# TensorE's passes of zeros counted for each chunk, in a fused state-space scan and transformer kernel on eight cores

## The chip, the cores and the metric

One Trainium2 chip, all eight of its NeuronCores. The time is that of the slowest core, in microseconds of the device. The batch has four images and each image is computed by two cores, one on the image as it stands and one on the image turned by half a turn; each of them writes half of the tokens. The cores don't talk to each other.

## The reference, cut to what matters

```python
# x: (4, 96, 64, 64).  Layer 0, in patches of 8x8 (L = 64 positions, DN = 192 channels, N = 16 states, K = 4 directions)
xc = silu(depthwise_conv3x3(ln(h) @ in_proj_w)); z = the other half
x_dbl = einsum('bkdl,kcd->bkcl', xs, x_proj_w)          # xs: rows, columns and both reversed
dts, Bs, Cs = x_dbl[:, :, :R], x_dbl[:, :, R:R+N], x_dbl[:, :, R+N:]
delta = softplus(einsum('bkrl,kdr->bkdl', dts, dt_w) + dt_b)
for l in range(L):                                       # for each direction k
    h = h * exp(delta[l] * A) + (delta[l] * u[l]) * B[l]
    y[l] = einsum('bkdn,bkn->bkd', h, C[l])
y = ln(y0 + y1 + y2 + y3 + D * xs) * silu(z) @ out_proj_w
x = x + alpha * (h + y)
# layer 1: a sparse 25x25 depthwise convolution of four channels; layers 2 and 3: linear attention and an 8-bit feed-forward layer
```

## The kernel before

**Tiling.** `space_block` computes layer 0 for one image in 8 chunks (`chunks = 8`), each a row of 8 patches, so T = 512 positions. A chunk is worked in NS = 32 steps, one for each direction k and each of 8 pairs of states. `token_block` follows with the other layers.

**A step.** TensorE's `choose_b` (L444) spreads one row of B over the partitions in the PSUM bank `b_bank`. VectorE multiplies it into `drive` (L794, two instructions) and runs two `tensor_tensor_scan` over it (L807), with `decay` from ScalarE (L623). GpSimd multiplies the states by C (L869). TensorE's `add` (L458) folds the result into `y_a` and `y_b`, three steps later (LAG = 3).

**Order on TensorE.** Every engine runs a main part in each step and then "beside" work, placed by hand in the table `STEPS_OF`. For TensorE step s is: `fill`, `add` of step s - 3, `choose_b` for step s + 1 (which first waits until VectorE has made `drive` of step s), then the beside work of that step. The beside work is for the chunk itself (delta units, `dt`, v from 2 up), for the next chunk (`CONV_A`, `CONV_B`, `RANK`, `PROJ`, the gates, and `dt` 0 and 1), for the one after that (`MEAN`, `VAR`) or for the chunk before (`post`). `run` leaves out what has no chunk: in chunk 0 there is no `post`, in chunk 6 no `MEAN` or `VAR`, and in chunk 7 only `dt` 2 to 5 and `post` are left.

**The passes of zeros.** `fill(n)` (L434) issues n matmuls of a broadcast zero, 128x128 by 128x512 in bf16, that add nothing into `y_a`. How many is in the list `FILL`, worked out once: `OWN` = 10.5 passes is the work of a step itself, `passes` that of each beside piece, and what lacks to `KEEP` = 19 is filled; work over `ROOM` = 22 is carried to the next step. It counts every piece of `STEPS_OF` in every chunk, whether `run` issues it there or not:

```python
FILL = [0, 0, 1, 1, 1, 5, 1, 0, 0, 0, 1, 1, 1, 9, 5, 9, 9, 1, 1, 9, 5, 9, 5, 9, 5, 5, 5, 9, 5, 9, 0, 4]
```

The passes of entry s are issued at the start of step s + 1, ahead of `add`; those of entry 31 at step 0 of the next chunk. Chunk 0 issues none before step 4. There are 988 in all.

Of the kernel before, what the change touches and what calls it, by code (L numbers as in the profile page):

```python
# [42 lines left out]
NS = len(STEPS)  # L43
# [29 lines left out]
MEAN, VAR, CONV_A, CONV_B, RANK, PROJ, GATE_A, GATE_B = range(8)  # L73
USES = 8
TAPS_OF = ((0, 1), (2, 3), (4, 5), (6,), (7, 8)), ((0, 1), (2,), (3, 4), (5, 6), (7, 8))
# [31 lines left out]
PARTS = {engine: sorted(((step, what, n, part) for (what, n), steps in places.items() for part, step in enumerate(steps) if step is not None),  # L107
                        key=lambda place: place[0]) for engine, places in STEPS_OF.items()}

OWN, KEEP, ROOM = 10.5, 19, 22
PASSES = {("prep", RANK): 8, ("prep", PROJ): 8, ("post", 0): 8, ("post", 1): 8, ("post", 2): 16}


def passes(what, n, part):
    return 4 * len(TAPS_OF[n - CONV_A][part]) if what == "prep" and n in (CONV_A, CONV_B) else PASSES.get((what, n), 4)


def fills():  # L120

    left, out = 0, []
    for s in range(NS):
        work = left + OWN + sum(passes(what, n, part) for step, what, n, part in PARTS["tensor"] if step == s)
        out.append(max(0, math.ceil(KEEP - work)))
        left = max(0, work - ROOM)
    return out


FILL = fills()  # L130

START = [("prep", 0, n) for n in (MEAN, VAR, CONV_A, CONV_B, RANK, PROJ)] + [("dt", 0, 0), ("dt", 0, 1)] + [
    ("prep", 0, GATE_A), ("prep", 0, GATE_B), ("prep", 1, MEAN), ("prep", 1, VAR)]

# [1 line left out]
def chunk_of(c, what, n):  # L136

    if what in ("post", "late"):
        return c - 1 - (what == "late")
    if what == "dt":  # L140
        return c + 1 if n < 2 else c
    return c + 2 if n in (MEAN, VAR) else c + 1


def space_block(nc, d, image, chunks):

    with ExitStack() as ctx:
# [78 lines left out]
        work = ps("work", [128, T])  # L226
# [54 lines left out]
        def run(name, main, work_part, start=START):  # L281

            beside = PARTS[name]
            for what, c, n in start:
                for part in range(len(STEPS_OF[name].get((what, n), ()))):
                    work_part(what, c, n, part)
            for c in range(chunks):
                for s in range(NS):
                    main(c, s)
                    for step, what, n, part in beside:  # L290
                        if step == s and 0 <= chunk_of(c, what, n) < chunks:
                            work_part(what, chunk_of(c, what, n), n, part)
            main(chunks, None)
            for step, what, n, part in beside:
                if what == "post":
                    work_part(what, chunks - 1, n, part)
# [105 lines left out]
        def _(pe):  # L402
# [7 lines left out]
            def main(c, s):  # L410
                if s is None:
                    for r in range(NS - LAG, NS):
                        add(c - 1, r)
                    return
                if not (c or s):
                    pe.wait_ge(setup_dve, 10)
                    choose_b(0, 0)
                if s > LAG or (c and s < LAG):
                    fill(FILL[s - 1])
                if s >= LAG:  # L420
                    add(c, s - LAG)
                elif c:
                    add(c - 1, NS + s - LAG)

                if s + 1 < NS:
                    choose_b(c, s + 1)
                elif c + 1 < chunks:
                    choose_b(c + 1, 0)

            def fill(n):  # L430

                nothing = zeros[:, 0:1]
                for _ in range(n):
                    pe.matmul(y_a[:, :], nothing.broadcast_to([128, 128]), nothing.broadcast_to([128, T]), start=False, stop=False,  # L434
                              skip_group_check=True)

            def choose_b(c, s):
                k, n = STEPS[s]
                if s or c:
                    pe.wait_ge(driven, at(c, NS, s))  # L440
                if s == 0:
                    pe.wait_ge(prep_act, at(c, PA, ACT_PROJ))
                ranks = slice(32 * k, 32 * k + 32)
                pe.matmul(b_bank[:, :], sel[ranks, n, :], proj[ranks, c % 2, :], start=True, stop=True).then_inc(b_ready, 1)  # L444

            def add(c, s):

                k, n = STEPS[s]
                if s == 0 and c:
                    pe.wait_ge(post_act, at(c - 1, QA, EVACUATED_A))  # L450
                pe.wait_ge(weighted, at(c, NS, s + 1))

                def fold_into(dst, s, t):
                    src = hs[:, at(c, NS, s) % STATES, t, :]
                    if STEPS[s][0] % 2:
                        src = src.rearrange("p (w j i) -> p w j i", w=NP, j=PS)
                        dst = dst.rearrange("p (w i j) -> p w j i", w=NP, j=PS)
                    return pe.matmul(dst, fold[:, :], src, start=s < 1 + (t == TILES - 1), stop=t < TILES - 1 and s == NS - 1,  # L458
                                     skip_group_check=True)

                if s == SKIP_A:
                    pe.matmul(y_a[:, :], skip_a[:, :], xs[:, c % 2, 0, :], start=False, stop=False, skip_group_check=True)

                if s == SKIP_B:
                    pe.matmul(y_b[0:DB, :], skip_b[:, :], xs[0:DB, c % 2, 2, :], start=False, stop=False, skip_group_check=True)
                for t in range(TILES - 1):
                    fold_into(y_a[t * DB:(t + 1) * DB, :], s, t)

                if s % 2:
                    if s == 1 and c:  # L470
                        pe.wait_ge(post_act, at(c - 1, QA, EVACUATED))
                    for r in (s - 1, s):
                        fold_into(y_b[r % 2 * DB:(r % 2 + 1) * DB, :], r, TILES - 1).then_inc(y_added, 1)
# [96 lines left out]
            def work_part(what, c, n, part):  # L570
# [4 lines left out]
                else:  # L575
                    post(c, n, part)

            run("tensor", main, work_part)

        @block.scalar  # L580
# [942 lines left out]
```

## Time and profile before

| | us |
|---|---|
| median of 3 runs | 1598.47 |
| lowest of them | 1597.48 |
| the profiled execution | 1597.98 |
| its span on the slowest core (core 2) | 1596.2 |
| the fastest core (core 3) | 1584.8 |

On core 2 TensorE is busy for 1410.0 us (88%), VectorE for 1391.8 (87%), GpSimd for 1197.4 (75%) and ScalarE for 938.1 (59%). The span of a core runs from its first to its last instruction; 1.8 us of the profiled execution lie around the longest span. The granted clock of TensorE is shown as a share of 2.4 GHz: 0.5 is its lower level of 1.2 GHz, and 0.918 is the mean of core 2. Steps and chunks are placed in the trace by the scans, two to a step; on core 2 chunk 0 begins with the first scan at 81.6 us and chunk 7 at 1237.3, and the last scan ends at 1400.2.

### The profile page before, as it was taken

The numbers are of one execution on the slowest core, as the hardware profiler recorded it, in microseconds if no ns is written. First come the engines' busy times: TensorE is split into PE (matmuls) and PEld (weight loads), VectorE is DVE, ScalarE is ACT, GpSimd is POOL, SyncE is SP. The second block draws the span as 40 slices with busy tenths as digits, with TensorE's granted clock in tenths as the row PEclk, the third lists the DMA queues.
The fourth block names the chain that finished last, engine by engine and source line by source line (L and its number), as shares of the span: only waits on it lengthen the run. The fifth ranks groups of instructions, "written<-read, shape, count | busy, mean of one in ns | idle before, by whom it ended". The sixth has DMA issues, their size and how long they took to land. (4 is left out here: it accounts for less than half of the span.)

```text
span 1596.2 us, 14221 instructions; the slowest of 8 cores (1584.8 to 1596.2 us)
## 1 busy us (share of the span) xinstructions
PE 1410.0 (88%) x4366; PEld 414.3 (26%) x4366; DVE 1391.8 (87%) x1229; ACT 938.1 (59%) x1457; POOL 1197.4 (75%) x518
## 2 busy tenths in 40 slices
PE   4699999999999999999999999999999788863986
PEld 1122222222222222222222222222222122211432
DVE  2197999999999999999999999999999999914374
ACT  3663675757576657566765676567646554313584
POOL 3067898888888888888888889898988897612252
PEclk9666998999999999999999999999999888966998
DMA  5332332423332433333233323232323332102000
GB/s 148 71 83 64 99 99 77 105 73 113 90 105 74 110 94 91 90 84 111 80 106 86 106 83 106 86 106 85 105 87 105 82 102 79 40 6 56 1 1 20
DMA packets 66118, 132.06 MB, mean 83 GB/s; under 512 B 14517, under 2 KB 15897, under 8 KB 65914
## 3 DMA queue, kind: packets, MB, share of 16 engines
q1 hardware_dynamic: 66042, 131.15, 30.4%
q8 instruction: 35, 0.57, 0.2%
q14 instruction: 41, 0.34, 0.1%
HBM read 76.05 MB, written 4.65 MB: 51 GB/s over the span
## 5 line engine op out<-in xcount | busy, mean ns | idle before, releaser
L869 POOL TENSOR_TENSOR hs<-hs,c_all 128x1536 f32<-128x1536 f32 x256 | 883.2, 3451 | 193.8 <-DVE hs L807 193.8
L807 DVE TENSOR_TENSOR_SCAN hs<-decay,drive 128x1024 f32<-128x1024 f32 (+1 forms) x512 | 867.0, 1733 | 0.1
L623 ACT ACTIVATE decay<-dd,a_neg 128x504 f32<-128x504 f32 x768 | 490.8, 704 | 372.6 <-DVE hs L807 372.3
L794 DVE TENSOR_TENSOR drive<-dd,b_bank 128x1024 f32<-128x1024 f32 (+1 forms) x512 | 460.4, 943 | 35.2 <-PE b_bank L444 35.2
L444 PE MATMUL b_bank<-proj,sel 32*128 32x512 f32 x512 | 300.2, 667 | 85.1 <-DVE drive L794 83.9
L458 PE MATMUL y_a<-hs,fold 128*64 128x512 f32 x1024 | 293.0, 653 | 3.7 <-POOL hs L869 3.3
L434 PE MATMUL y_a<-zeros 128*128 128x512 bf16 x988 | 263.1, 398 | 0.0
L444 PEld LDWEIGHTS b_bank<-proj,sel 32*128 32x128 f32 x512 | 77.5, 189 | 311.8 <-DVE drive L794 252.9
L434 PEld LDWEIGHTS y_a<-zeros 128*128 128x128 bf16 x988 | 90.6, 101 | 232.0 <-issue 159.3
L501 PE MATMUL spare<-pad,w_tap 97*128 97x512 f32 x270 | 150.5, 681 | 0.0
L458 PE MATMUL y_b<-hs,fold 128*64 128x512 f32 x512 | 138.1, 619 | 0.0
L458 PEld LDWEIGHTS y_a<-hs,fold 128*64 128x64 f32 x1024 | 52.9, 141 | 141.3 <-issue 127.5
L501 PEld LDWEIGHTS spare<-pad,w_tap 97*128 97x128 f32 x270 | 48.8, 202 | 93.4 <-issue 93.4
L458 PEld LDWEIGHTS y_b<-hs,fold 128*64 128x64 f32 x512 | 39.1, 146 | 83.1 <-issue 82.6
L887 POOL TENSOR_TENSOR low<-low,ex 128x512 f32<-128x512 f32 x46 | 58.6, 1273 | 1.0
L895 POOL TENSOR_TENSOR stage<-stage,xs 128x512 f32<-128x512 f32 x46 | 58.8, 1279 | 0.0
L892 POOL TENSOR_TENSOR stage<-stage,low 128x512 f32<-128x512 f32 x46 | 58.8, 1278 | 0.0
L889 POOL TENSOR_TENSOR stage<-lg,stage 128x512 f32<-128x512 f32 x46 | 58.7, 1277 | 0.0
L533 PE MATMUL work<-dts,w_dt 32*128 32x512 f32 (+1 forms) x96 | 56.1, 665 | 2.1 <-ACT stage L686 1.2
L635 ACT ACT_TABLE_LOAD x32 | 41.1, 1283 | 23.2 <-PE work L501 12.3
L685 ACT ACTIVATE ex<-work 128x512 f32<-128x512 f32 x48 | 28.3, 590 | 44.6 <-issue 28.1
L1358 POOL TENSOR_TENSOR xa<-xa,tok_rs 96x512 f32<-96x512 f32 x16 | 20.8, 1299 | 44.4 <-ACT tok_rs L1287 44.4
(188 smaller groups left out, 1054.6 us busy)
## 6 DMA issues: line engine op xcount, KB each, us to landing
c_all<-crow_scratch SPq DMA_DIRECT2D x512, 128.0 KB, 3.0
dd<-stage SPq DMA_DIRECT2D x192, 256.0 KB, 4.4
crow_scratch<-proj SPq DMA_DIRECT2D x8, 256.0 KB, 3.3
image<-in_x SPq DMA_DIRECT2D x4, 384.0 KB, 6.0
act_scratch<-hs SPq DMA_DIRECT2D x1, 1536.0 KB, 7.3
hact<-act_scratch SPq DMA_DIRECT2D x8, 192.0 KB, 2.5
hprep<-act_scratch SPq DMA_DIRECT2D x7, 192.0 KB, 3.2
strips<-field_scratch SPq DMA_DIRECT2D x4, 286.0 KB, 5.0
```

Source lines behind the costliest of these rows:

```text
L434: pe.matmul(y_a[:, :], nothing.broadcast_to([128, 128]), nothing.broadcast_to([128, T]), start=False, stop=False, skip_group_check=True)
L444: pe.matmul(b_bank[:, :], sel[ranks, n, :], proj[ranks, c % 2, :], start=True, stop=True).then_inc(b_ready, 1)
L458: return pe.matmul(dst, fold[:, :], src, start=s < 1 + (t == TILES - 1), stop=t < TILES - 1 and s == NS - 1, skip_group_check=True)
L501: i = pe.matmul(bank[:, :], w_tap[:, t, m, :], pad[:, :, m // 3:m // 3 + PS, m % 3:m % 3 + PS], start=m == 0, stop=m == 8)
L623: i = act.activation(dst[:, :, lo:hi], src[:, :, lo:hi], ACT.Exp, scale=a_neg[:, k, t, n:n + 1])
L794: dve.tensor_tensor(drive[:, tiles, :], dd[:, place_no(c, k) % PLACES, tiles, 1, :], b_bank[:, :].rearrange("p (o t) -> p o t", o=1).broad ...
L807: dve.tensor_tensor_scan(dst, dec, drv, 0.0, ALU.mult, ALU.add).then_inc(scan_done, 1)
L869: pool.tensor_tensor(r, r, c_all[:, at(c, NS, s) % CRING, :].rearrange("p (o t) -> p o t", o=1).broadcast_to([128, TILES, T]), ALU.mult).t ...
L887: pool.tensor_tensor(low[:, n % 2, :], low[:, n % 2, :], ex[:, :], ALU.add).then_inc(dt_pool, 1)
L889: pool.tensor_tensor(tile[:, 0, :], lg[:, :], tile[:, 0, :], ALU.add).then_inc(dt_pool, 1)
L892: pool.tensor_tensor(tile[:, 0, :], tile[:, 0, :], low[:, n % 2, :], ALU.add).then_inc(dt_pool, 1)
L895: pool.tensor_tensor(tile[:, 1, :], tile[:, 0, :], xs[:, c % 2, 2 if kind else k % 2, :], ALU.mult).then_inc(dt_pool, 1)
```

## The change

The list `FILL` goes and a function `fills(c, chunks)` of the same arithmetic comes, which counts only the pieces that `run` issues in chunk c. Entry 31 is taken from the chunk before when its passes are issued. Nothing else changes: no wait, no order, no other instruction, and not the three constants.

```diff
-def fills():
+def fills(c, chunks):
     left, out = 0, []
     for s in range(NS):
-        work = left + OWN + sum(passes(what, n, part) for step, what, n, part in PARTS["tensor"] if step == s)
+        work = left + OWN + sum(passes(what, n, part) for step, what, n, part in PARTS["tensor"]
+                                if step == s and 0 <= chunk_of(c, what, n) < chunks)
         out.append(max(0, math.ceil(KEEP - work)))
         left = max(0, work - ROOM)
     return out
-FILL = fills()
...
                 if s > LAG or (c and s < LAG):
-                    fill(FILL[s - 1])
+                    fill(fills(c, chunks)[s - 1] if s else fills(c - 1, chunks)[NS - 1])
```

In chunks 1 to 5 the counts are those of before. Worked out from the tables, with the place where the passes are issued:

| chunk | step: passes before > after |
|---|---|
| 0 | 4: 1 > 5; 7: 1 > 9; 9: 0 > 4; 10: 0 > 1; 11: 1 > 9; 31: 0 > 9 |
| 1 | 0: 4 > 9 |
| 6 | 27: 5 > 9; 29: 5 > 9 |
| 7 | 1: 0 > 5; 2: 0 > 9; 4: 1 > 5; 5: 1 > 9; 8: 0 > 5; 9: 0 > 1; 10: 0 > 9; 12, 13, 18, 19: 1 > 9; 21, 23, 25, 26, 27, 29: 5 > 9 |

That is 144 passes more (39 + 8 + 97, by the entries of chunks 0, 6 and 7): 1132 in all.

## Rows read from the trace of the kernel before

**Rows 1.** The page, part 5, costliest groups of instructions, core 2.

```profile
L807 DVE TENSOR_TENSOR_SCAN hs<-decay,drive 128x1024 f32<-128x1024 f32 (+1 forms) x512 | 867.0, 1733 | 0.1
```

**Rows 2.** In order of time, core 2, chunk 7, steps 13 and 14.

```profile
1304.31 3.38 DVE L807 TENSOR_TENSOR_SCAN hs<-decay,drive 128x1024 f32<-128x1024 f32 x2
...
1306.45 4.02 PE L434 MATMUL y_a<-zeros 128*128 128x512 bf16 x9
...
1309.33 3.38 DVE L807 TENSOR_TENSOR_SCAN hs<-decay,drive 128x1024 f32<-128x1024 f32 x2
...
1313.77 1.26 PE L434 MATMUL y_a<-zeros 128*128 128x512 bf16 x5
1313.87 1.83 DVE L794 TENSOR_TENSOR drive<-dd,b_bank 128x1024 f32<-128x1024 f32 x2 [1.16 <-PE b_bank L444]
```

**Rows 3.** Span and mean granted clock of cores 2, 4 and 6.

```profile
core 2: 1596.2 us, clock 0.918
...
core 4: 1590.5 us, clock 0.921
...
core 6: 1592.5 us, clock 0.918
```

**Rows 4.** VectorE's waits, core 2: from 82.9 to 112 us, then 112 to 257.

```profile
DVE drive L794 <- PE b_bank L444: 3.6, 3, 2.5
...
DVE drive L794 <- PE b_bank L444: 9.9, 3, 4.9
```

**Rows 5.** VectorE's waits from 112 to 257 us: core 4, then core 6.

```profile
DVE drive L794 <- PE b_bank L444: 2.9, 2, 1.6
...
DVE drive L794 <- PE b_bank L444: 5.8, 3, 3.4
```

**Rows 6.** VectorE's waits in chunk 7 (1237 to 1401 us): cores 2, 4, 6.

```profile
DVE drive L794 <- PE b_bank L444: 2.3, 3, 1.2
...
DVE drive L794 <- PE b_bank L444: 2.3, 3, 0.9
...
DVE drive L794 <- PE b_bank L444: 2.2, 3, 0.9
```

**Rows 7.** VectorE's waits from 257 to 1237 us: cores 3, 4, 6.

```profile
DVE drive L794 <- PE b_bank L444: 2.0, 2, 1.4
...
DVE drive L794 <- PE b_bank L444: 11.4, 10, 1.4
...
DVE drive L794 <- PE b_bank L444: 7.4, 5, 4.3
```

**Rows 8.** Busy time by stretch, core 2: chunk 0, then chunk 7.

```profile
81.60:256.50 174.90, 163.48 (x456) 46.06 (x458) 161.33 (x130) 100.36 (x156) 138.59 (x57) 0.82 0.34 87
1237.30:1400.20 162.90, 138.20 (x412) 37.27 (x412) 160.57 (x129) 77.73 (x127) 130.30 (x50) 0.90 0.27 74
```

**Rows 9.** Busy time by stretch, core 2, within chunk 0.

```profile
106.40:120.10 13.70, 12.08 (x43) 3.26 (x39) 12.96 (x12) 11.15 (x17) 7.91 (x3) 1.00 0.59 123
120.10:147.40 27.30, 26.61 (x38) 7.29 (x40) 19.31 (x16) 12.00 (x21) 20.37 (x11) 0.50 0.30 79
250.10:256.90 6.80, 5.27 (x10) 1.46 (x12) 6.80 (x7) 3.73 (x6) 6.45 (x3) 0.52 0.20 66
```

**Rows 10.** In order of time, core 2, chunk 0, steps 4 to 8.

```profile
104.77 0.63 PE L434 MATMUL y_a<-zeros 128*128 128x512 bf16 x1
...
108.88 1.83 DVE L794 TENSOR_TENSOR drive<-dd,b_bank 128x1024 f32<-128x1024 f32 x2 [0.74 <-PE b_bank L444]
...
120.79 2.07 PE L444 MATMUL b_bank<-proj,sel 32*128 32x512 f32 x2 [2.31 <-DVE drive L794]
...
122.79 3.78 PE L501 MATMUL spare<-pad,w_tap 97*128 97x512 f32 x4
...
134.22 1.83 DVE L794 TENSOR_TENSOR drive<-dd,b_bank 128x1024 f32<-128x1024 f32 x2 [4.94 <-PE b_bank L444]
```

**Rows 11.** In order of time, core 7, chunk 5, step 8.

```profile
949.78 1.83 DVE L794 TENSOR_TENSOR drive<-dd,b_bank 128x1024 f32<-128x1024 f32 x2 [4.44 <-PE b_bank L444]
```

More of the change, by code:

```diff
@@ L108 @@
                         key=lambda place: place[0]) for engine, places in STEPS_OF.items()}
[L112 to L117, printed above, removed]
-def fills():
-    left, out = 0, []
-    for s in range(NS):
-        work = left + OWN + sum(passes(what, n, part) for step, what, n, part in PARTS["tensor"] if step == s)
-        out.append(max(0, math.ceil(KEEP - work)))
-        left = max(0, work - ROOM)
-    return out
-FILL = fills()
 START = [("prep", 0, n) for n in (MEAN, VAR, CONV_A, CONV_B, RANK, PROJ)] + [("dt", 0, 0), ("dt", 0, 1)] + [
@@ L142, in chunk_of, with passes @@
     return c + 2 if n in (MEAN, VAR) else c + 1
+OWN, KEEP, ROOM = 10.5, 19, 22
+PASSES = {("prep", RANK): 8, ("prep", PROJ): 8, ("post", 0): 8, ("post", 1): 8, ("post", 2): 16}
+def passes(what, n, part):
+    return 4 * len(TAPS_OF[n - CONV_A][part]) if what == "prep" and n in (CONV_A, CONV_B) else PASSES.get((what, n), 4)
+def fills(c, chunks):
+    left, out = 0, []
+    for s in range(NS):
+        work = left + OWN + sum(passes(what, n, part) for step, what, n, part in PARTS["tensor"]
+                                if step == s and 0 <= chunk_of(c, what, n) < chunks)
+        out.append(max(0, math.ceil(KEEP - work)))
+        left = max(0, work - ROOM)
+    return out
 def space_block(nc, d, image, chunks):
```

## The prediction

> **What bounds the kernel now.** I read the costliest groups first. VectorE's scans are 867.0 us of the span with 0.1 us idle ahead of them [rows 1], and in a step at full clock VectorE does its two scans and two products back to back: from 1304.31 to 1309.33 us is one step, 5.02 us [rows 2]. So VectorE sets the step, and 256 steps of 5.02 are 1285 us of core 2's 1596.2 [rows 3]. What is lost on top is lost where VectorE waits. Its list of waits has a single line, `drive` for `b_bank` of TensorE, and the sums by stretch tell where: on core 2 3.6 us up to 112 us, then 9.9 us in the rest of chunk 0 [rows 4]. The rest of chunk 0 costs core 4 2.9 us and core 6 5.8 [rows 5], chunk 7 costs cores 2, 4 and 6 2.3, 2.3 and 2.2 [rows 6], and the six chunks between cost 2.0 on core 3, 11.4 on core 4 and 7.4 on core 6 [rows 7]. The windows show the state of the clock there: 0.82 in chunk 0 of core 2 and 0.90 in chunk 7 [rows 8]; within chunk 0 it is 1.00 from 106.4 to 120.1 us, 0.50 from 120.1 to 147.4 and 0.52 around the chunk's end [rows 9]. The order in time shows how one becomes the other. TensorE had idled 2.31 us in step 6 before `b_bank` at 120.79; the clock fell to 1.2 GHz; the four convolution passes of step 7 then took 3.78 us and VectorE waited 4.94 us for the next `b_bank` [rows 10]. A low clock alone costs nothing: from 250.1 to 256.9 it was 0.52 and VectorE was busy for all 6.80 us [rows 9]. It costs when TensorE has much to do in that step.
>
> **The change, part by part.** *Passes where nothing waits for them.* The clock decides their price. At full clock five of them take 1.26 us, at 1.2 GHz nine take 4.02 [rows 2] and a single one 0.63 [rows 10]: (4.02 - 0.63) / 8 = 0.42 us each at the low level, some 0.22 at the full one (half of it, and five of these with one tail fit the 1.26). Behind the passes on TensorE stand `add` and `choose_b` of the next step, and for `b_bank` waits VectorE. In step 7 of chunk 0 eight more are 8 x 0.22 = 1.8 us, and they lie in the 2.31 us that TensorE waited for VectorE [rows 10]; the other places are brought from 10.5 or 14.5 passes to 19 or 19.5, some 4.2 us of the 5.02. So at full clock the 144 passes, 32 us of TensorE, cost the path nothing. The cover is that idle time; at 1.2 GHz it is gone and nine passes alone made VectorE wait 1.16 us [rows 2].
>
> *Chunk 0 from step 5.* TensorE's idle time before the fall at 120.1 is filled. I expect the clock to stay up, as it mostly does in the same steps of chunks 1 to 6. Of the 9.9 us on core 2 I don't take all: those chunks, with these very counts, still have 2.0 to 11.4 us of waits for six [rows 7], 0.3 to 1.9 a chunk; I take 1.2. Gain on core 2: 9.9 - 1.2 = 8.7 us; on core 6 5.8 - 1.2 = 4.6; on core 4 2.9 - 1.2 = 1.7 [rows 4, 5].
>
> *Step 4 of chunk 0.* Here the clock is still low from the start of the kernel: the one pass takes 0.63 us and VectorE waits 0.74 for the `b_bank` behind it [rows 10]. Four more at the low level push it by 4 x 0.42 = 1.7 us; if the clock rises when it does now (106.4 on core 2 [rows 9]), some work behind them runs at full clock in exchange. Bounds 0 (a core whose clock is up by then) and 1.7; I take 1.0, nearer the upper end because the 0.74 us of wait say that no slack is left. Loss: 1.0 on cores 2 and 6; 0 on core 4, whose clock was up by then (its share of waits is the smallest).
>
> *Chunk 7.* The 97 passes go where TensorE has nearly nothing. Now 2.3 us are lost in three waits [rows 6], one of them behind nine passes at 1.2 GHz that were there already, after a step that had only one [rows 2]. Filled, the steps before them no longer let the clock fall. Again I leave 1.2 us: gain 1.1 on each core. The bounds are all of the 2.3, and a loss, priced below. Chunks 1 and 6 have 13 more passes in steps that are light; I cost them at nothing, since the low clock there cost nothing [rows 9], between 0 and the 1.2 us of one bad place [rows 2].
>
> *The rest.* The token stage, from the last scan's end at 1400.2 us to the span's end, has no such passes and starts after the same last steps; no change. No wait, DMA or instruction of another engine is touched; SP's and GpSimd's queues keep their order.
>
> *The sum.* Core 2: 1596.2 - 8.7 + 1.0 - 1.1 = 1587.4. Core 6: 1592.5 - 4.6 + 1.0 - 1.1 = 1587.8. Core 4: 1590.5 - 1.7 - 1.1 = 1587.7 [rows 3]. So the worst core changes, and the maximum moves less than core 2 does: the slowest of eight is now 1587.8. With 1.8 us around the span (1597.98 - 1596.2) it is 1589.6. The profiled execution is 0.5 us below the median of the runs; I give 1590, a gain of 8.5 us or 0.5%.
>
> One rule of the notes makes the gain larger. The Trainium skill, "TensorE: Matmul & The Clock Gate", section "Terms", says that the penalty is about the throttled time times (1 - K/N), which is half of it at the low level. This case's trace disagrees: by it the 6.8 us at 0.52 would have cost over 3 us, and nothing was lost [rows 9]. What it would give is the fourth rival.
>
> **The rivals.** *1. Given back.* The clock falls elsewhere. Each core's moments of low clock depend on its timing, and the steps of chunks 1 to 6 cost 11.4 us on core 4 and 2.0 on core 3 [rows 7]. With every core's times shifted, a core like 6 may draw 4's waits: 1587.8 + (11.4 - 7.4) = 1591.8, and with the 4.44 us of one heavy step at low clock, as core 7 has in a chunk whose counts don't change [rows 11], 1596.2: time 1598. For it speaks that fully counted chunks lose this too; against it, that one of these must fall on a core that is slow already. Its middle is 1595.
>
> *2. Slower: the passes become the load.* Where the clock is low in a filled step, TensorE has 19.5 passes' worth at 0.42 us, 8.2 us against VectorE's 5.02, so 3.2 us of loss. It decides from the point at which more than (8.7 + 1.1 - 1.0) / 3.2, some three, of the filled steps of a slow core meet the low level without being the ones that raise it. If the five falls of chunk 7 (its 0.90 is 2 x 0.10 x 162.9 = 33 us of low clock [rows 8]) all come as now, each into a filled step, they cost 5 x 3.2 = 16 instead of 2.3: core 2 ends at 1588.5 + 13.7 = 1602.2, the time is 1604. For it: nine passes at low level are seen to hold `b_bank` back by 1.16 us [rows 2]. Against: there the step before had one pass, and in 120.1 to 147.4 the clock came back once TensorE was busy for 26.61 of 27.30 us [rows 9], so a filled step ends the low stretch by itself.
>
> *3. It doesn't do what it says.* The fall at 120.1 comes anyway, since step 4 to 6 keep their share of waiting, and the eight passes of step 7 lie on top: 8 x 0.42 = 3.4 us more in chunk 0, chunk 7 as forecast: 1598.0 + 3.4 + 1.0 - 1.1 = 1601. Against it stands that chunks 1 to 6 have the same counts from step 4 on and seldom fall in step 7.
>
> *4. Every us of low clock costs half.* All low clock of the two chunks after 112 us would go: 2 x 0.18 x 174.9 = 63 us less 25 before 106.4 in chunk 0, and 33 in chunk 7 [rows 8], half of 71 is 35: 1598 - 35 = 1563. It would need TensorE to be the bound of every step, and VectorE's waits there are 12.2 us in all [rows 4, 6]. They also cap every gain: without the three sums of core 2 (3.6, 9.9, 2.3) it ends at 1580.4.
>
> **How the numbers follow.** Forecast 0.62, 1590, its own range 1585 to 1594. Given back 0.24, at 1595. Passes as load 0.07, at 1604; the fall comes anyway 0.06, at 1601; the last rival 0.01. The range takes in the forecast and most of the first rival, with bounds 1584 (all 9.9 or 5.8 and the 2.2 gone on the slow cores: 1592.5 - 5.8 - 2.2 + 1.8 = 1586, and a lucky draw in between) and 1598: 1584 to 1598. A measurement of this kernel can tell about 2% from no change; that is 1566.5 and 1630.4. Faster by over 2% 0.01 (the fourth rival), within 2% 0.97, slower 0.02 (the second rival in both chunks, with ten or more steps of 3.2 us).
>
> **What the profile after would show.** 1132 passes. In chunk 0 of each core the clock at 1.00 after its first rise up to step 12 or so, and VectorE's waits after 112 us near 1 us instead of 2.8 to 9.9. In step 4 five passes at the low level and a wait of 1.5 to 2.5 us for the `b_bank` behind them. Chunk 7 with a clock above 0.97 and under 1.5 us of waits. The core that ends last is another than core 2, and its waits are mostly those of chunks 1 to 6. What would make it wrong: a fall of the clock between 112 and 160 us in spite of the passes, or nine passes of some 4 us each in chunk 7 with `b_bank` late behind them.

## The result, and the profile after

Twelve runs of each: 1590.6 us in the median after, 1600.1 before; the ratio of the runs is 0.9933, with a 95% interval of 0.9904 to 0.9962. Runs in which the cores of one die were slowed are left out of every ratio and every mean span here, though not of the medians. The profiled execution took 1587.5 us, its slowest core 1585.7. A second measure is steadier than the slowest core: the mean span of the eight cores is 1590.9 us before (23 runs, of the first set of experiments) and 1580.2 after (9 runs), 10.7 us less. The maximum stands 7.7 us over that mean after (standard error 1.0), and 6.0 and 6.9 in the two sets of runs before: whether the slowest core gains less than the mean isn't shown.

Spans and clock of four cores after, against [rows 3]:

```profile
core 0: 1573.1 us, clock 0.944
...
core 2: 1585.7 us, clock 0.937
...
core 4: 1582.7 us, clock 0.939
...
core 6: 1583.3 us, clock 0.937
```

VectorE's waits on core 2, from its first scan to 114 us, in chunks 1 to 6, and in chunk 7 (between 114 us and the end of chunk 0 there is no row at all), against [rows 4, 6]:

```profile
DVE drive L793 <- PE b_bank L443: 5.9, 3, 3.1
...
DVE drive L793 <- PE b_bank L443: 6.5, 5, 1.4
...
DVE drive L793 <- PE b_bank L443: 1.2, 1, 1.2
```

Busy time by stretch on core 2: chunk 0, chunk 7, and the stretch after the clock's first rise in chunk 0 (columns as in [rows 8]: length, busy us of PE, PEld, DVE, ACT and POOL, clock, DMA share, GB/s):

```profile
81.60:248.60 167.00, 161.18 (x499) 47.03 (x499) 160.92 (x129) 100.18 (x156) 138.57 (x57) 0.90 0.38 91
1226.70:1388.30 161.60, 149.76 (x509) 44.37 (x509) 160.34 (x129) 77.63 (x127) 130.43 (x50) 0.97 0.30 76
109.00:164.00 55.00, 51.82 (x166) 15.58 (x163) 52.67 (x43) 35.85 (x55) 45.46 (x19) 1.00 0.42 104
```

Chunk 0 is 167.0 us long where it was 174.9, at a clock of 0.90 instead of 0.82, and from 109 to 164 us the clock is at its full level without a break, where it was at 1.2 GHz for 27.3 us [rows 9]. The order in time in steps 4 to 7 of chunk 0, against [rows 10]:

```profile
104.70 2.34 PE L433 MATMUL y_a<-zeros 128*128 128x512 bf16 x5
...
111.19 1.83 DVE L793 TENSOR_TENSOR drive<-dd,b_bank 128x1024 f32<-128x1024 f32 x2 [3.13 <-PE b_bank L443]
...
119.40 2.14 PE L433 MATMUL y_a<-zeros 128*128 128x512 bf16 x9
...
123.11 1.12 PE L443 MATMUL b_bank<-proj,sel 32*128 32x512 f32 x2 [0.56 <-DVE drive L793]
...
126.50 1.80 DVE L793 TENSOR_TENSOR drive<-dd,b_bank 128x1024 f32<-128x1024 f32 x2
```

The reader sees both halves of the change here. The nine passes of step 7 (one before) take 2.14 us at full clock and leave TensorE 0.56 us of idle time where it had 2.31; the clock stays up, and `drive` at 126.50 waits for nothing. The five of step 4 (one before) take 2.34 us at 1.2 GHz, and `drive` behind them waits 3.13 us instead of 0.74; some 1.0 us of that is the passes, as worked out below.

By stretch, the mean wait of a core for `b_bank` (first scan to 114 us; to the end of chunk 0; chunks 1 to 6; chunk 7) was 3.8, 5.0, 7.5 and 2.4 us in the profiled execution before, and is 4.7, 0.0, 5.8 and 0.3 after, each the mean of the eight cores' sums from the list of waits. It falls by 8.0 us in all; the mean span of the same two executions falls by 8.4, from 1590.3 to 1581.9. So nearly all of the change's gain is VectorE's wait for `b_bank`.

The 1.7 us that chunks 1 to 6 lose lie in chunk 1 alone: it had 2.0 us of waits a core before and has none on any core after, while chunks 2 to 6 have 5.5 before and 5.8 after. VectorE's waits in chunk 1 of core 2 before (257 to 421 us), which has no row after:

```profile
DVE drive L794 <- PE b_bank L444: 2.5, 2, 1.4
```

### The profile page after: what moved, and what is told of

Its sections match the earlier page's. It is cut to its first block and busy times, and to the rows that moved or that the text cites. A ratio compares the mean times of both kernels' runs of the same rounds, so it can differ in the third digit from the quotient of the medians.

```text
span 1585.7 us, 14509 instructions; the slowest of 8 cores (1573.1 to 1585.7 us)
## 1 busy us (share of the span) xinstructions
PE 1415.0 (89%) x4510; PEld 422.0 (27%) x4510; DVE 1391.1 (88%) x1229; ACT 938.3 (59%) x1457; POOL 1197.8 (76%) x518
## 5 line engine op out<-in xcount | busy, mean ns | idle before, releaser
L443 PE MATMUL b_bank<-proj,sel 32*128 32x512 f32 x512 | 293.6, 653 | 68.0 <-DVE drive L793 66.9
L433 PE MATMUL y_a<-zeros 128*128 128x512 bf16 x1132 | 293.6, 394 | 0.0
L457 PE MATMUL y_a<-hs,fold 128*64 128x512 f32 x1024 | 285.3, 637 | 3.6 <-POOL hs L868 3.3
L433 PEld LDWEIGHTS y_a<-zeros 128*128 128x128 bf16 x1132 | 103.6, 101 | 248.8 <-issue 161.3
L500 PE MATMUL spare<-pad,w_tap 97*128 97x512 f32 x270 | 146.5, 665 | 0.0
L886 POOL TENSOR_TENSOR low<-low,ex 128x512 f32<-128x512 f32 x46 | 58.6, 1274 | 1.0
L634 ACT ACT_TABLE_LOAD x32 | 41.1, 1283 | 23.9 <-PE work L500 11.9
L1353 POOL TENSOR_TENSOR x<-xf,tok_rs 96x512 fp8e5<-96x512 f32 x12 | 15.9, 1329 | 50.5 <-ACT tok_rs L1286 50.5
```

The costliest lines, as they stand in the source:

```text
L500: i = pe.matmul(bank[:, :], w_tap[:, t, m, :], pad[:, :, m // 3:m // 3 + PS, m % 3:m % 3 + PS], start=m == 0, stop=m == 8)
L886: pool.tensor_tensor(low[:, n % 2, :], low[:, n % 2, :], ex[:, :], ALU.add).then_inc(dt_pool, 1)
```

## Experiments

All are compared with the kernel before, run on the same chip in turn. The first four experiments go with the first set of runs before, the last four with the second. The mean span is that of the eight cores, with the standard error:

| run | time, median, us | ratio to before, interval | mean span, us | mean clock |
|---|---|---|---|---|
| before (first set) | 1598.3 | | 1590.9 ± 0.3 | 0.921 |
| before (second set) | 1599.5 | | 1590.5 ± 0.4 | 0.921 |
| after | 1590.6 | 0.9933, 0.9904 to 0.9962 | 1580.2 ± 0.8 | 0.940 |
| e1_chunk0 | 1592.4 | 0.9955, 0.9939 to 0.9972 | 1583.4 ± 0.7 | 0.930 |
| e2_last | 1598.4 | 0.9991, 0.9981 to 1.0 | 1589.0 ± 0.7 | 0.931 |
| e3_none | 1655.8 | 1.0348, 1.0326 to 1.037 | 1649.6 ± 2.1 | 0.790 |
| e4_step4 | 1592.4 | 0.9959, 0.9939 to 0.9979 | 1580.8 ± 0.7 | 0.939 |
| e5_keep20 | 1586.5 | 0.9924, 0.9899 to 0.995 | 1580.0 ± 0.7 | 0.948 |
| e6_keep22 | 1624.8 | 1.0164, 1.0147 to 1.0181 | 1620.5 ± 0.2 | 0.958 |
| e7_warm | 1582.2 | 0.9897, 0.9879 to 0.9916 | 1572.2 ± 0.9 | 0.952 |
| e8_warm_keep20 | 1575.4 | 0.9854, 0.9838 to 0.9871 | 1570.9 ± 0.5 | 0.960 |

The changed kernel was timed in a set of its own, so between it and an experiment differences of a few us of mean span are only indicative.

**One half of the change: chunk 0 alone.**

```diff
-fill(fills(c, chunks)[s - 1] if s else fills(c - 1, chunks)[NS - 1])
+fill((fills(c, chunks) if c == 0 else fills(1, chunks))[s - 1] if s
+     else (fills(0, chunks) if c == 1 else fills(1, chunks))[NS - 1])
```

> Only the counts of chunk 0 (and of its last step, issued at step 0 of chunk 1) are the new ones; chunks 6 and 7 keep those of before, so 39 of the 144 passes are added. Theory (the clock's fall at step 7 of chunk 0 is what the change takes away): nearly all of the gain is here, 1598 to 1600 before becomes 1591 to 1593 and the mean span of the eight cores falls by 4 to 5 us; no core waits over 1 us for b_bank between 112 and 257 us. Rival (the gain comes from chunk 7, whose clock is low longest): 1597 to 1599, and the mean span moves by under 2 us.

1592.4 us, and the mean span falls by 7.5. Of the eight cores six have no wait for `b_bank` between 114 us and the end of chunk 0, and two have one of 1.2 us, where none over 1 was expected. Core 2 is still the slowest, at 1591.6, and its rows say why: 11.4 us in chunks 1 to 6 and the old 2.3 in chunk 7.

```profile
DVE drive L793 <- PE b_bank L443: 11.4, 10, 1.4
...
DVE drive L793 <- PE b_bank L443: 2.3, 3, 0.9
```

The core means fell by more than expected (7.5 against 4 to 5). The part that was not in the sum is in chunks 1 to 6, which have their old counts but for the nine passes instead of four at step 0 of chunk 1: they wait 3.9 us a core in this execution, 7.5 before. Chunk 1 waits 0.4 of it, 2.0 before.

**The other half: chunks 6 and 7 alone.**

```diff
+fill((fills(c, chunks) if c >= 6 else fills(1, chunks))[s - 1] if s
+     else (fills(c - 1, chunks) if c == 7 else fills(1, chunks))[NS - 1])
```

> Only the counts of chunks 6 and 7 are the new ones, 105 passes; chunk 0 keeps those of before. Theory: VectorE's waits of 2.2 to 3.0 us in chunk 7 shrink below 1.3 on each core, the mean span falls by about 2 us, the time is 1596 to 1598. Rival (passes in light steps are a load once the clock is low): waits in chunk 7 grow past 3 us and the time is 1600 or more.

1598.4 us, 0.9991 (0.9981 to 1.0), not to be told apart from before by the time; the mean span falls by 1.9 us. In chunk 7 five cores wait for nothing and three for 0.9 to 1.2 us; before, each waited 2.2 to 3.0. The slowest core of the profiled execution, core 5, has 4.7 us in chunk 0 after 114 us, as before, 11.9 in chunks 1 to 6 and 1.2 in chunk 7:

```profile
DVE drive L793 <- PE b_bank L443: 4.7, 2, 3.5
...
DVE drive L793 <- PE b_bank L443: 11.9, 9, 4.5
...
DVE drive L793 <- PE b_bank L443: 1.2, 1, 1.2
```

Chunk 1 still has 1.7 us of waits a core here. So 105 of the 144 passes bring a fifth of the gain. The rival had the passes as a load there; they aren't one. The two halves' gains in mean span, 7.5 and 1.9, come to 9.4 of the whole change's 10.7.

**No passes at all.**

```diff
-fill(fills(c, chunks)[s - 1] if s else fills(c - 1, chunks)[NS - 1])
+fill(0)
```

> No pass of zeros anywhere (988 less than before). Theory (the passes hold the clock up, and low clock costs only in steps where TensorE has much to do): the mean clock falls from 0.92 to under 0.75 and the chunks lengthen by 10 to 35 us each, since some 12 of 32 steps hold 18 passes' worth of work, 7.9 us at 1.2 GHz against 5.02: time 1680 to 1880. Rival (every us of low clock costs half): the loss is half of all the low time, and steps without beside work lengthen as well. Rival (the passes themselves are the load): no slower than before.

1655.8 us: slower, as the theory has it, but by 57 us and not by 80 to 280, and the clock is at 0.790, not under 0.75. Chunks 1 to 6 cost 64.5 us of waits a core, 10.7 a chunk. On core 2 chunks with 14.3 us (chunks 2, 4, 6) and with 5.7 (3, 5) take turns; one of the heavier kind waits 6.0 us in step 8 and 3.7 to 3.9 in step 9. Chunk 3, of the lighter kind, by stretch (the whole; two steps at the low level without a wait; steps 7 and 8), and the two `drive` that wait longest in it or just ahead of it:

```profile
603.60:771.50 167.90, 146.32 (x370) 36.64 (x370) 162.24 (x131) 105.30 (x164) 141.01 (x59) 0.84 0.37 91
751.40:761.50 10.10, 9.90 (x18) 2.25 (x18) 10.10 (x10) 5.12 (x9) 8.84 (x4) 0.55 0.77 169
638.80:653.40 14.60, 14.60 (x24) 3.61 (x22) 10.12 (x10) 9.66 (x17) 13.57 (x7) 0.61 0.18 47
```

```profile
601.91 1.83 DVE L793 TENSOR_TENSOR drive<-dd,b_bank 128x1024 f32<-128x1024 f32 x2 [3.35 <-PE b_bank L443]
...
651.66 1.83 DVE L793 TENSOR_TENSOR drive<-dd,b_bank 128x1024 f32<-128x1024 f32 x2 [4.48 <-PE b_bank L443]
```

From 751.4 to 761.5 the clock is 0.55, so mostly at the low level, and VectorE is busy for all 10.10 us of these two steps. In steps 7 and 8, with the convolution's passes and two other pieces, VectorE is busy for 10.12 of 14.60 us and TensorE for all of them. My estimate took all 12 steps with beside work at the low level. In the trace TensorE is busy without a break once it has more work than VectorE, and its clock rises within the next step or two, so few steps of a chunk pay: of the 64.5 us, 56 lie in steps 8, 9 and 31. This settles the prediction's fourth rival. By the mean clock a core spends 2 x 0.210 x 1649.6 = 693 us at the low level and 2 x 0.079 x 1590.9 = 251 in the kernel before; half of the difference would be 221 us, and the mean span grew by 59.

**The four passes of step 4 undone.**

```diff
+fill(1 if not c and s == LAG + 1 else fills(c, chunks)[s - 1] if s else fills(c - 1, chunks)[NS - 1])
```

> The changed kernel, but step 4 of chunk 0 keeps its one pass of before where the change issues five. Theory (these four run at 1.2 GHz right ahead of a b_bank that VectorE waits for): VectorE's waits up to 115 us shrink by 0.4 to 1.2 us on cores whose clock rises after 106 us, the mean span falls by about 0.8 us against the changed kernel, time 1590 to 1591, not to be told apart by the time. Rival (without them the clock falls again in steps 5 to 8): waits of 3 us and more return at step 8 and the mean span is 3 us longer than with the whole change.

Inconclusive in time: 1592.4 us, its interval 0.9939 to 0.9979 overlaps that of the change, and the mean span is 1580.8 against 1580.2. In the waits the sign is the theory's. Core 2 again has the 3.6 us of before up to 114 us instead of 5.9, and the mean of eight cores is 4.3 against 4.7; much of core 2's difference is the moment at which its clock rises, 106.5 here and 109.4 after the change (see below). The rival is out: no core waits more than 1.2 us between 114 us and the end of chunk 0, so the four passes of step 4 are not what keeps the clock up there.

```profile
DVE drive L793 <- PE b_bank L443: 3.6, 3, 2.5
```

**A few more passes everywhere.**

```diff
-OWN, KEEP, ROOM = 10.5, 19, 22
+OWN, KEEP, ROOM = 10.5, 20.5, 22
```

> The changed kernel with KEEP at 20.5 instead of 19: 1364 passes instead of 1132, one or two more in nearly every filled step of all chunks, and 1 or 2 in steps that had none. Theory (the waits left in chunks 1 to 6 come from falls of the clock after steps in which TensorE still idles 0.8 to 0.9 us): the clock rises from 0.937 to 0.96 or more, the waits of chunks 1 to 6, on average 6 us a core, shrink to under 3, and the time is 1584 to 1587. Rival (passes are a load where the clock falls all the same): the falls stay and each costs one or two passes of 0.42 us more in every step it meets, time 1591 to 1596.

1586.5 us and a clock of 0.948, where 0.96 or more was expected. The waits of chunks 1 to 6 shrink to 1.7 us a core in this execution, from 5.8 after the change, and the maximum stands 5.4 us over the mean instead of 7.7. Chunk 7 goes the other way, 1.2 us a core against 0.3. The mean span, 1580.0, is that of the change; in the two profiled executions alone it is 1579.5 against 1581.9. So the theory's mechanism is seen, and its gain in time is not shown: the interval overlaps with that of the change, and these two were timed in different sets. Core 1, one of the better ones, in chunks 1 to 6 and in chunk 7 (the slowest, core 5, has 4.5 and 1.5):

```profile
DVE drive L793 <- PE b_bank L443: 0.8, 2, 0.4
...
DVE drive L793 <- PE b_bank L443: 1.5, 1, 1.5
```

**Passes up to the limit of TensorE.**

```diff
+OWN, KEEP, ROOM = 10.5, 22, 22
```

> The changed kernel with KEEP at 22: 1789 passes, three more in nearly every step, so that TensorE has 22 passes' worth, 4.8 us at full clock, in each step of 5.02 us. Theory: the clock stays up in nearly all of chunks 1 to 7 (0.97 there and more), no step costs over 5.1 us but step 11 of each chunk (VectorE's own work), time 1582 to 1586. Rival (no slack is left on TensorE): b_bank is late by some tenths of a us in steps with beside work even at full clock, and each fall of the clock costs 4 us and more: time 1600 to 1620.

1624.8 us: the theory fell, and the rival's reason stands, at more than its price. The clock does stay up in chunks 1 to 7 (a single fall on each core, in chunk 7, of 7 us on core 2 and 3.4 on the others). Every core nevertheless loses 4.4 us a chunk in listed waits, at full clock, and chunk 3 is 167.4 us long on core 2, against 161.8 to 161.9 for a chunk without waits after the change. Chunk 3 of core 2, and steps 25 and 26 of it:

```profile
588.70:756.10 167.40, 165.96 (x567) 50.71 (x575) 163.03 (x132) 105.61 (x164) 143.07 (x60) 1.00 0.35 92
```

```profile
725.21 1.12 PE L443 MATMUL b_bank<-proj,sel 32*128 32x512 f32 x2
...
726.26 1.10 PE L487 MATMUL work<-hprep,centre_c 96*96 96x512 f32 x2
...
727.20 1.91 PE L433 MATMUL y_a<-zeros 128*128 128x512 bf16 x8
...
729.04 1.07 PE L464 MATMUL y_b<-xs,skip_b 64*64 64x512 f32 x2
...
730.04 1.08 PE L457 MATMUL y_a<-hs,fold 128*64 128x512 f32 x4
...
731.05 1.12 PE L443 MATMUL b_bank<-proj,sel 32*128 32x512 f32 x2
...
732.20 1.83 DVE L793 TENSOR_TENSOR drive<-dd,b_bank 128x1024 f32<-128x1024 f32 x2 [0.71 <-PE b_bank L443]
```

From one `b_bank` to the next, 725.21 to 731.05, TensorE works without a gap for 5.84 us on what the count takes for 22.5 passes: the step's own work, `MEAN`, eight passes of zeros, and the `skip_b` product that no entry counts. VectorE needs 5.02 and waits 0.71. The prediction's price of 0.22 us a pass was right for the zeros (eight take 1.84 to the next start), but the real pieces are dearer than their counts. At 19 the slack covers that error; at 22 nothing is left.

**Passes before and in the first steps.** The clock is low up to 109 us (0.53 from 59 us on, by the profile after), since TensorE waits for ScalarE between the first pieces and has no passes in steps 0 to 3 of chunk 0. The first passes overwrite `y_a` instead of adding to it.

```diff
+                if not c and 0 < s <= LAG:
+                    fill(7, True)
...
             def work_part(what, c, n, part):
...
+                fill({("prep", 0, CONV_B): 12 if part == 4 else 0, ("dt", 0, 0): 4, ("dt", 0, 1): 14, ("prep", 0, GATE_A): 9,
+                      ("prep", 0, GATE_B): 9, ("prep", 1, MEAN): 5}.get((what, c, n), 0), True)
```

> The changed kernel with passes of zeros also before the first step (12 after the first convolutions, then 4, 14, 9, 9 and 5 where TensorE waits for ScalarE) and seven in each of steps 1 to 3 of chunk 0. Theory (the clock is low from 59 to 108 us because TensorE idles there, and the 5 to 6 us that VectorE loses in steps 2 to 4 come from that): the clock is up from some 60 us on, steps 2 to 4 of chunk 0 take 5.02 us, the mean span falls by 5 to 7 us against the changed kernel, time 1583 to 1586. Rival (these passes lie on the way to the first b_bank): the first scan starts 2 to 5 us later than at 81.6 us, steps 2 to 4 cost more than now, time 1592 to 1596.

1582.2 us, 0.9897 (0.9879 to 0.9916), the mean span 1572.2, 8.0 under that of the change where 5 to 7 were expected. On core 3 the clock is 0.93 from 59 to 109 us, the first scan starts at 78.4 us (80.3 to 82.8 in the profile after) and the steps that follow take 5.0 to 5.2 us:

```profile
59.00:109.00 50.00, 45.86 (x140) 15.16 (x139) 37.73 (x35) 36.18 (x54) 25.11 (x11) 0.93 0.47 113
```

```profile
78.40 3.40 DVE L810 TENSOR_TENSOR_SCAN hs<-decay,drive 128x1024 f32<-128x1024 f32 x2 [0.22 <-ACT decay L626]
...
83.43 3.39 DVE L810 TENSOR_TENSOR_SCAN hs<-decay,drive 128x1024 f32<-128x1024 f32 x2
...
88.60 3.39 DVE L810 TENSOR_TENSOR_SCAN hs<-decay,drive 128x1024 f32<-128x1024 f32 x2
...
93.62 3.39 DVE L810 TENSOR_TENSOR_SCAN hs<-decay,drive 128x1024 f32<-128x1024 f32 x2
```

VectorE's waits for `b_bank` from its first scan to 114 us are 1.0 us a core where they were 4.7, and the start is 4 us earlier (77.5 us on average against 81.6). Core 3 is one of the two best cases: on five others the clock is low again from 75 or 76 to 86 us and one step costs 1.4 to 1.5 us more. The earlier start is a second gain, which I had not expected: the pieces ahead of the first scan run mostly at full clock too.

**Both.**

> Both of the two edits, the passes before and in the first steps and KEEP at 20.5. Theory: the gains add, since they lie in different chunks: mean span 8 to 10 us under that of the changed kernel and the time 1578 to 1582, with 1573 as the floor that 256 steps of 5.02 us, VectorE's own 1.3 us a chunk, the start and the token stage leave. Rival (one takes back what the other gives): no faster than the better of the two alone.

1575.4 us, 0.9854 (0.9838 to 0.9871), faster than before by 1.5%, the best of all and below the 1578 to 1582 expected. The mean span is 1570.9, 9.3 us under that of the change. Most of that is the passes at the start, which have 8.0 alone; what 20.5 adds in the mean, 1.3 us, isn't clear of the two standard errors of 0.9 and 0.5. The maximum, though, stands only 2.3 us over the mean instead of 7.4, and the interval lies below that of the run with the early passes alone.

```profile
core 0: 1572.2 us, clock 0.959
...
core 2: 1574.1 us, clock 0.958
...
core 4: 1566.8 us, clock 0.961
...
core 6: 1571.6 us, clock 0.960
```

```profile
DVE drive L797 <- PE b_bank L445: 2.1, 6, 0.4
...
DVE drive L797 <- PE b_bank L445: 2.6, 1, 2.6
```

## Why the prediction held, and where its terms were off

*What bounds the kernel.* Right. VectorE sets the step, and what moved is its wait for `b_bank`, in the places named.

*Passes at full clock cost the path nothing.* Right at KEEP 19, and nearly so at 20.5. Nine at 119.40 took 2.14 us inside the idle time; the run at KEEP 22 shows that the cover was thin: with three more a step the cover is gone and a chunk costs 4.4 us.

*Chunk 0 from step 5.* Right in kind and under-sized: 9.9 us expected to shrink by 8.7 on core 2, the whole 9.9 went; on cores 4 and 6 all of 2.9 and 5.8 where 1.7 and 4.6 were booked. The 1.2 us that I left there, from the mean of chunks 1 to 6, were not lost. I had argued from "these very counts" of those chunks; by the table of the change the counts of chunk 0 are others (9 at step 7, where chunk 1 has 1), and what is alike is the sum of work and passes. In chunks 1 to 6 after the change 3.2 of the 5.8 us come in steps 2 and 4, behind steps 0 to 2, in which TensorE still has gaps of some 0.9 us that no pass fills; that these gaps bring the falls is argued, not tested.

*Step 4 of chunk 0.* The loss is real and about as large as the 1.0 us booked, though core 2 waits 5.9 us up to 114 where it waited 3.6. The other 1.3 us are the moment at which the clock rises, 109.4 instead of 106.4 us. That is no work of the passes: its low stretch had begun at 61.6 instead of 58.6 us, long before them. Core 7, whose clock rises at nearly the same moment in both (108.3 and 108.8 us), shows the passes alone, first before, then after:

```profile
104.31 0.63 PE L434 MATMUL y_a<-zeros 128*128 128x512 bf16 x1
...
109.55 1.83 DVE L794 TENSOR_TENSOR drive<-dd,b_bank 128x1024 f32<-128x1024 f32 x2 [1.88 <-PE b_bank L444]
```

```profile
104.55 2.34 PE L433 MATMUL y_a<-zeros 128*128 128x512 bf16 x5
...
110.78 1.83 DVE L793 TENSOR_TENSOR drive<-dd,b_bank 128x1024 f32<-128x1024 f32 x2 [2.86 <-PE b_bank L443]
```

That is 1.0 us for four passes. What was mis-sized is the wait itself: I took core 2's 0.74 us for the usual one, and the five other cores whose clock rose late had 1.8 to 2.2 before. On core 4, where 0 was booked since its clock was up by then (at 100.7 us), the clock rose at 106.7 and the waits went from 1.4 to 4.4 us. An early rise comes on two of the eight cores before and on one after, so the mean of all eight (4.7 against 3.8) holds some of this chance too.

*Chunk 7.* Gain 1.1 booked, 2.1 measured in the profiled executions (2.4 to 0.3) and 1.9 in mean span by the run with this half alone. On six of the eight cores nothing holds `b_bank` up there; on cores 2 and 7 five passes of step 4 still meet the low level, for 1.2 and 0.9 us. Rival 2 didn't come. The clock there is 0.97 on core 2, not above it.

*Chunks 1 to 6* were booked at no change, and here a term is missing. They went from 7.5 to 5.8 us a core, and to 3.9 in the run with chunk 0 alone. What goes is chunk 1: 2.0 us before, 0.0 after, 0.4 and 0.3 in the runs with chunk 0 alone and without the four passes of step 4, against 1.7 in the run that leaves chunk 0 as it was. With one execution of eight cores each, that points to the counts of chunk 0, the nine passes at its step 31 and at step 0 of chunk 1 among them; before, the clock of every core fell for 3.4 or 6.8 us between 242 and 257 us. Which of the passes does it no run singles out. Low clock at that border cost nothing on the spot [rows 9], and I had booked these passes at nothing for that reason. Chunks 2 to 6 wait as much as before (5.5 and 5.8), unevenly: after the change core 0 has 1.1 us in chunks 1 to 6 and cores 1 and 6 have 8.1. So the giving back of rival 1 doesn't show in the mean of the cores; on a single core one execution can't tell it from chance.

*The sum.* 1590 forecast, 1590.6 measured. That it came out so well is partly luck, since terms that were off on both sides cancelled: the cores' spans fell by 10.7 us in the mean where the sums for cores 2, 6 and 4 gave 8.8, 4.7 and 2.8, and the maximum of the runs after stood 7.7 us over their mean where the three sums, 1587.4 to 1587.8, had these cores end together. The slowest core after, core 2 at 1585.7, is not another one, as I had forecast: it is the core that paid 5.9 us ahead of 114 us, 6.5 in the middle and 1.2 at the end. The waits of chunk 7 on core 2, 1.2 us, are as forecast; the wait behind the five passes of step 4, 3.13 us, is above the 1.5 to 2.5 given; the waits of chunk 0 after 112 us are 0.0 rather than near 1.

*The low clock's price.* Of the Trainium skill's rule in "TensorE: Matmul & The Clock Gate", "Terms", that the penalty is about the throttled time times (1 - K/N), half of it at the low level, the run without passes is the clearest test here: 442 us more at the low level cost 59 us and not 221. Even in its steps 7 and 8, where TensorE is busy for all 14.60 us, some 2 x 0.39 x 14.60 = 11.4 us at the low level cost VectorE 4.48 us and not 5.7.

## What to carry to other kernels

Filler on an engine whose clock follows its activity is priced by where the path's slack is: nothing while the step has idle time at full clock, much of it at the low level (1.0 us for four passes of 0.42 in step 4) or when the step is full. Count the filler for the work that really stands in each iteration, the first and the last above all, and start it before the main loop: with the middle filled to 19, the edges had more left to give (10.7 and 8.0 us of mean span) than more passes in the middle (none that shows). With eight cores, look at the mean span beside the maximum, since falls of the clock scatter between cores. A rise or fall that comes at another moment on the same core can be as large as the effect of an edit: compare cores on which it came at the same one.

## What the runs showed of the hardware that I had not expected

Low clock was mostly free. Without any passes a core spent some 693 us at 1.2 GHz instead of 251, and the kernel lost 59 us of mean span. TensorE's clock rose by itself in the steps where it became the bound, which keeps a loss to some 3 to 6 us in a step (4.48 us at 651.66, 6.0 in step 8 of the heavier chunks).

The timing of the clock repeats: two cores of the profile after, 1 and 6, have the same 8.1 us of waits in chunks 1 to 6, 2.6 of them in chunk 4 and 5.5 in chunk 5 on both. The slowest core stood 2.1 us over the mean of the eight when the clock hardly fell in the scan stage (KEEP 22) and 2.3 with both edits, against 7.7 in the changed kernel. Few runs stand behind these (three, three and nine), but they fit that most of the distance comes from falls of the clock that some cores have and others don't.
